# Two feature chunks of graph 0 as plain fp32 products, head weights loaded by feature chunk, and new engine programs

## The edit

Graph 0's chunks 0 and 1 become plain fp32 products of the loaded x and the loaded weights, with no split. The head weights are loaded in three parts that are the three chunks; the high and low parts are made by chunk, the low part of chunk 0 on VectorE (`w_low0`). `adj` and `consts` move from ScalarE's queue to SyncE's, behind the third x load. Products of ones: 9 ahead of the first `spread_a` stay, the 4, 2 and 2 ahead of features0 of graphs 0 and 1 and features2 of graph 0 go, 2 ahead of features1 of graph 0 are new. All four engine programs and all bank places are new.

```diff
--- before.py
+++ after.py
@@
-        ("spread_a", (0, 1, 2, 3)),
-        ("features0", (4, 5, 11, 12, 13, 33, 37, 40)),
-        ("features1", (6, 7, 18, 19, 20, 21, 23, 65)),
-        ("features2", (8, 9, 10, 17, 30, 31, 32, 67)),
-        ("scores1", (14, 15, 16, 24, 34, 36, 41, 74)),
+        ("spread_a", (0, 1, 5, 7)),
+        ("features0", (2, 4, 10, 12, 18, 19, 20, 22)),
+        ("features1", (3, 6, 8, 9, 11, 46, 78, 83)),
+        ("features2", (13, 14, 16, 23, 25, 26, 43, 44)),
+        ("scores1", (15, 17, 21, 30, 34, 35, 49, 71)),
...
-        ("x_hi", (0, 3, 9, 10, 13, 14, 16, 30)),
-        ("w_heads_hi", (1, 2, 5, 6)),
-        ("wh_out0", (4, 7, 18, 19, 20, 46, 55, 68)),
+        ("x_hi", (0, 2, 6, 7, 11, 18, 19, 22)),
+        ("w_heads_hi", (1, 3, 5)),
+        ("wh_out0", (4, 8, 14, 16, 24, 35, 50, 56)),
...
-        ("x_lo", (0, 4, 7, 8, 10, 11, 12, 20)),
+        ("x_lo", (0, 4, 7, 8, 10, 12, 13, 15)),
         ("split_a", (1,)),
-        ("fold_heads", (2, 3, 5, 6)),
-        ("masks", (9,)),
+        ("fold_heads", (2, 5, 9, 11)),
+        ("w_low0", (3,)),
+        ("masks", (6,)),
...
-        ("w_heads_lo", (0, 1, 2, 3)),
+        ("w_low1", (0,)),
+        ("w_low2", (1,)),
...
 FILL = {
     ("spread_a", 0): 9,
-    ("features0", 0): 4,
-    ("features0", 1): 2,
-    ("features2", 0): 2,
+    ("features1", 0): 2,
 }
...
             load_x(0)
-            for h in range(GH):
-                sp.dma_start(w_in[:, h, :, :], w_heads[h]).then_inc(s_win[h], 16)
-                if h == 1:
+            for c, part in enumerate((w_chunk0, w_chunk1, w_chunk2)):
+                sp.dma_start(w_in[:, :, chunk[c]], part).then_inc(s_win[c], 16)
+                if c == 0:
                     load_x(1)
             load_x(2)
+            sp.dma_start(adj_i[:, :], adj).then_inc(s_adj, 16)
+            sp.dma_start(const[:, :], consts).then_inc(s_const_in, 16)
             load_x(3)
...
             def features(g, c):
 
-                heads = -(-min((c + 1) * CW, HF) // F)
-                pe.wait_ge(s_xhi, g + 1)
-                if g == 0:
-                    pe.wait_ge(s_whi, heads)
+                cols = slice(c * CW, (c + 1) * CW)
+                if g == 0 and c < CH - 1:
+                    if c == 0:
+                        pe.wait_ge(s_xt[0], 16)
+                    pe.wait_ge(s_win[c], 16)
+                    dst = take(f"wh{c}", g)
+                    for k in range(KT):
+                        last = mm(dst[:, 0:CW], xt[:, g, k, :], w_in[:, k, cols], start=(k == 0), stop=(k == KT - 1))
+                    last.then_inc(s_whmm[c], 1)
+                    return
+                first = 0 if c == CH - 1 else 1
+                pe.wait_ge(s_xsplit, g + 1)
+                if g == first:
+                    pe.wait_ge(s_whi, c + 1)
                     if c == CH - 1:
                         pe.wait_ge(s_fold, 1)
...
-                if g == 0:
-                    pe.wait_ge(s_wlo, heads)
+                if g == first:
+                    pe.wait_ge(s_wlo[c], 1)
...
-                activation(w_hi[:, :, h * F:(h + 1) * F], w_in[:, h, :, :], ACT.Copy).then_inc(s_whi, 1)
+                activation(w_hi[:, :, chunk[h]], w_in[:, :, chunk[h]], ACT.Copy).then_inc(s_whi, 1)
...
+            def w_low0(_):
+                dve.wait_ge(s_whi, 1)
+                V.tensor_tensor(w_lo[:, :, chunk[0]], w_in[:, :, chunk[0]], w_hi[:, :, chunk[0]].bitcast(fp32),
+                                ALU.subtract).then_inc(s_wlo[0], 1)
...
             def fold_heads(h):
 
-                dve.wait_ge(s_win[h], 16)
+                for c in range(CH):
+                    if chunk[c].start < (h + 1) * F and chunk[c].stop > h * F:
+                        dve.wait_ge(s_win[c], 16)
...
-            def w_heads_lo(h):
-                pool.wait_ge(s_whi, h + 1)
-                P.tensor_tensor(w_lo[:, :, h * F:(h + 1) * F], w_in[:, h, :, :],
-                                w_hi[:, :, h * F:(h + 1) * F].bitcast(fp32), ALU.subtract).then_inc(s_wlo, 1)
+            def w_low(c):
+                pool.wait_ge(s_whi, c + 1)
+                P.tensor_tensor(w_lo[:, :, chunk[c]], w_in[:, :, chunk[c]], w_hi[:, :, chunk[c]].bitcast(fp32),
+                                ALU.subtract).then_inc(s_wlo[c], 1)
```

More of the change, by code:

```diff
@@ L11 @@
     "tensor": [
-        ("spread_a", (0, 1, 2, 3)),
[7 rows of a table removed]
-        ("features_out_a", (42, 45, 48, 70, 81, 87, 88, 106)),
-        ("features_out_b", (43, 46, 53, 71, 83, 91, 94, 108)),
[3 rows of a table removed]
[L25 to L30, removed]
[6 rows of a table removed]
@@ L37 @@
-        ("out_projection", (153, 154, 157, 171, 174, 183, 190, 191)),
+        ("spread_a", (0, 1, 5, 7)),
[7 rows of a table added]
+        ("features_out_a", (32, 47, 51, 64, 67, 89, 102, 118)),
+        ("features_out_b", (33, 48, 52, 65, 68, 91, 103, 119)),
[3 rows of a table added]
+        ("transpose_gat", (45, 70, 82, 90, 94, 107, 123, 137)),
+        ("ffn_up", (74, 93, 111, 139)),
+        ("ffn_down", (79, 80, 97, 98, 114, 115, 142, 143)),
+        ("transpose_x1", (99, 100, 109, 117, 127, 129, 154, 158)),
+        ("keys", (105, 125, 144, 162)),
@@ L38 @@
+        ("queries", (106, 124, 151, 164)),
[6 rows of a table added]
+        ("out_projection", (138, 145, 161, 167, 175, 185, 190, 191)),
     ],
     "scalar": [
-        ("x_hi", (0, 3, 9, 10, 13, 14, 16, 30)),
-        ("w_heads_hi", (1, 2, 5, 6)),
[10 rows of a table removed]
-        ("wo_out", (61, 62, 73, 100, 113, 120, 124, 138)),
[3 rows of a table removed]
[L56 to L60, removed]
@@ L61 @@
-        ("k_out", (140, 151, 169, 183)),
-        ("q_out", (148, 154, 172, 184)),
[4 rows of a table removed]
-        ("rb_out", (163, 165, 173, 185, 186, 192, 201, 202)),
+        ("x_hi", (0, 2, 6, 7, 11, 18, 19, 22)),
+        ("w_heads_hi", (1, 3, 5)),
[10 rows of a table added]
+        ("attn_hi", (41, 42, 43)),
+        ("wo_out", (45, 66, 71, 93, 95, 120, 132, 147)),
[3 rows of a table added]
+        ("exp_gat", (55, 94, 105, 110, 118, 133, 143, 157)),
+        ("gt_out", (75, 97, 109, 119, 125, 135, 149, 162)),
+        ("hidden_out", (102, 123, 140, 165)),
+        ("x1t_hi_out", (129, 131, 139, 145, 163, 164, 176, 179)),
@@ L68 @@
+        ("k_out", (134, 155, 168, 182)),
+        ("q_out", (137, 160, 174, 185)),
[3 rows of a table added]
+        ("rb_out", (148, 161, 170, 178, 186, 190, 196, 201)),
+        ("p3t_out0", (156, 158, 171, 177, 183, 193, 198, 200)),
     ],
     "vector": [
-        ("x_lo", (0, 4, 7, 8, 10, 11, 12, 20)),
+        ("x_lo", (0, 4, 7, 8, 10, 12, 13, 15)),
         ("split_a", (1,)),
-        ("fold_heads", (2, 3, 5, 6)),
-        ("masks", (9,)),
-        ("max1", (13, 15, 22, 27, 28, 32, 35, 54)),
-        ("fold_out", (14, 17, 19, 21)),
[3 rows of a table removed]
@@ L79 @@
-        ("late_masks", (30,)),
[18 rows of a table removed]
-        ("v_out", (154, 158, 162, 176, 207, 220, 222, 235)),
-        ("at_norm", (160, 167, 189, 208, 209, 227, 238, 240)),
[4 rows of a table removed]
-        ("final_norm", (196, 197, 202, 224, 229, 239, 249, 250)),
+        ("fold_heads", (2, 5, 9, 11)),
+        ("w_low0", (3,)),
+        ("masks", (6,)),
+        ("max1", (14, 17, 21, 27, 28, 30, 41, 55)),
+        ("fold_out", (16, 18, 20, 22)),
[6 rows of a table added]
+        ("late_masks", (38,)),
[11 rows of a table added]
+        ("v_out", (112, 150, 181, 182, 211, 213, 220, 230)),
[4 rows of a table added]
@@ L105 @@
+        ("at_norm", (149, 157, 194, 198, 217, 231, 237, 240)),
[4 rows of a table added]
+        ("final_norm", (158, 195, 205, 219, 229, 242, 250, 251)),
     ],
     "gpsimd": [
-        ("w_heads_lo", (0, 1, 2, 3)),
-        ("attn_lo", (4, 6, 8)),
-        ("gat_b2", (5, 9, 11, 17, 24, 26, 31, 34)),
-        ("x_beta", (7, 10, 12, 18, 23, 25, 32, 35)),
[4 rows of a table removed]
+        ("w_low1", (0,)),
+        ("w_low2", (1,)),
+        ("x_beta", (2, 8, 11, 14, 17, 24, 31, 38)),
+        ("gat_b2", (3, 7, 9, 12, 18, 26, 32, 37)),
+        ("attn_lo", (4, 5, 6)),
[4 rows of a table added]
@@ L118 @@
 BANKS = {
[11 rows of a table removed]
-    "gat": (7, 7, 0, 3, 7, 1, 3, 4),
[13 rows of a table removed]
-    "hid": (5, 4, 4, 6),
-    "k": (7, 6, 1, 2),
-    "q": (6, 4, 3, 5),
[11 rows of a table added]
+    "gat": (7, 3, 3, 2, 0, 7, 3, 5),
[13 rows of a table added]
+    "hid": (5, 2, 3, 6),
+    "k": (1, 6, 6, 2),
+    "q": (0, 2, 7, 7),
 }
@@ L199, in tile_places, with gat_then_attention_kernel @@
     return places
-def gat_then_attention_kernel(nc: bass.Bass, x_t0, x_t1, x_t2, x_t3, x, adj, consts, w_heads, a_heads, w_out, a_out, w_ffn, w_attn,
+def gat_then_attention_kernel(nc: bass.Bass, x_t0, x_t1, x_t2, x_t3, x, adj, consts, w_chunk0, w_chunk1, w_chunk2, a_heads, w_out, a_out, w_ffn, w_attn,
                               rows, bias_rows, out):
@@ L214, in gat_then_attention_kernel @@
     KT = F // 128
-    GH = w_heads.shape[0]
+    GH = 4
```

(29 more changed lines are left out.)

## What the kernel has to compute

```python
# layer 0: 4 heads, then one output head, both dense graph attention
Wh = einsum('bnf,hfo->bhno', x, W)            # [B,4,128,256]
e  = leaky_relu(Wh.a1[:, None] + Wh.a2[None]) # masked by adj
h  = elu(softmax(e) @ Wh)                     # heads side by side: 1024 columns
out = elu(gat_head(h, adj, W_out, a_out))
x = layernorm(x + layernorm(relu(out @ w1 + b1) @ w2 + b2 + out) * gamma + beta)
# layer 1: masked attention of 8 heads of 32, then Wo
x = layernorm(x + attention(x, adj, Wq, Wk, Wv) @ Wo.T + bo)
```

## Baseline

| quantity | value |
|---|---|
| time, median of 3 runs | 171.88 us (171.81 to 172.86) |
| the profiled execution's own time | 171.6 us |
| its span on the slowest core | 170.0 us (cores 169.1 to 170.0) |
| TensorE busy | 158.7 us (93%), 1177 instructions |
| ScalarE / VectorE / GpSimd busy | 119.3 / 109.4 / 40.3 us |
| TensorE busy, 6 to 10 and 10 to 14 us | 3.99 of 4.00, 3.44 of 4.00 us |
| TensorE busy, 14 to 50 us | 36.00 of 36.00 us |
| ScalarE busy, 30 to 50 us | 19.90 of 20.00 us |
| TensorE idle from 50 to 165 us | 3.75 us |
| chain that ended last, by engine | PE 75%, DVE 9%, issue 8%, ACT 3%, POOL 2% |
| granted TensorE clock while it works | 1.00 |

### Its profile

How to read it: one execution, slowest core, us unless ns; L and a number is a source line. 1 busy time by engine, 2 the same in 40 slices (tenths; PEclk the granted TensorE clock), 3 DMA queues, 4 the chain that set the end, 5 groups by cost and what they waited for, 6 DMA issues and landing times.

```text
span 170.0 us, 4554 instructions; the slowest of 8 cores (169.1 to 170.0 us)
## 1 busy us (share of the span) xinstructions
PE 158.7 (93%) x1177; PEld 134.7 (79%) x1177; DVE 109.4 (64%) x336; ACT 119.3 (70%) x417; POOL 40.3 (24%) x59
## 2 busy tenths in 40 slices
PE   5998999999999999999999899999899999998770
PEld 2577999999888889898888789798779778786640
DVE  1697249952576246339804973797998895779673
ACT  3344688999999999686525936577929959948700
POOL 0335000000000250622230774444422121011002
PEclk9999999999999999999999999999999999999997
DMA  3999997000000000000000000000000002000101
GB/s 110 245 308 251 301 190 224 0 4 0 2 0 4 2 0 6 0 0 0 4 0 0 4 0 6 0 0 0 6 0 6 0 2 96 0 6 31 37 31 62
DMA packets 4888, 8.22 MB, mean 48 GB/s; under 512 B 448, under 2 KB 3072, under 8 KB 4736
## 3 DMA queue, kind: packets, MB, share of 16 engines
q1 hardware_dynamic: 4496, 7.73, 16.0%
q10 hardware_dynamic: 368, 0.20, 0.7%
HBM read 6.89 MB, written 1.05 MB: 47 GB/s over the span
## 4 chain that ended last, share of the span: by engine, by line
PE 75%; DVE 9%; issue 8%; ACT 3%; POOL 2%; ACTq 1%; DVEq 1%; POOLq 0%
PE psum L506 17%; PE psum L494 8%; PE psum L449 4%; PE psum L442 4%; PE psum L445 4%; PE psum L643 3%; PE psum L615 3%; PE psum L543 3%; PE psum L552 2%; PE psum L635 2%; PE psum L474 2%; PE psum L482 2%; PE psum L571 2%; PE psum L527 2%; PE psum L573 2%
## 5 line engine op out<-in xcount | busy, mean ns | idle before, releaser
L506 PE MATMUL psum<-wout,em_all 128*128 128x258 f32 x128 | 30.0, 382 | 0.5 <-DVE em_all L941 0.5
L506 PEld LDWEIGHTS psum<-wout,em_all 128*128 128x128 f32 x128 | 23.5, 190 | 3.8 <-issue 0.7
L1116 POOL TENSOR_TENSOR rstd<-ve,neg_half 128x1 f32<-128x1 f32 x24 | 14.1, 591 | 51.7 <-DVE ve L972 51.6
L808 ACT ACTIVATE e_all<-psum,nb 128x128 f32<-128x128 f32 x64 | 22.7, 385 | 4.2 <-DVE nb L1024 4.2
L494 PE MATMUL psum<-p1t,wh 128*128 128x128 f32 x128 | 15.7, 276 | 0.1
L494 PEld LDWEIGHTS psum<-p1t,wh 128*128 128x128 f32 x128 | 15.0, 192 | 0.8 <-issue 0.6
L684 ACT ACTIVATE wh<-psum 128x344 f32<-128x344 f32 x24 | 10.5, 468 | 6.3 <-PE psum L449 6.3
L941 DVE SCALAR_TENSOR_TENSOR em_all<-em_all,psum 128x512 f32<-128x512 f32 x16 | 10.6, 682 | 6.3 <-ACT em_all L723 6.2
L808 ACT ACTIVATION_READ_ACCUMULATOR e_all<-psum,nb 128x1 f32 x64 | 14.4, 225 | 0.0
L442 PE MATMUL psum<-w_hi,xt_hi 128*128 128x344 f32 x48 | 13.3, 358 | 0.0
L701 ACT ACTIVATE e<-e,nm 128x128 f32<-128x128 f32 x32 | 12.6, 437 | 0.0
(11 more groups left out here) (130 smaller groups left out, 402.4 us busy)
## 6 DMA issues: line engine op xcount, KB each, us to landing
em_all<-w_heads SPq DMA_DIRECT2D x4, 256.0 KB, 5.9
wout<-w_out SPq DMA_DIRECT2D x1, 1024.0 KB, 10.9
xn<-x SPq DMA_DIRECT2D x1, 1024.0 KB, 18.2
out<-fin SPq DMA_DIRECT2D x8, 128.0 KB, 1.7
ffn_w<-w_ffn SPq DMA_DIRECT2D x1, 768.0 KB, 12.5
xt<-x_t SPq DMA_DIRECT2D x1, 512.0 KB, 7.6
gt<-w_attn SPq DMA_DIRECT2D x2, 256.0 KB, 11.7
row<-rows SPq DMA_DIRECT2D x1, 384.0 KB, 15.7
```

Of the source, the lines that this page charges most:

```text
L506: last = mm(dst, em[g % R_EM][:, t, :], wout[:, t, :], start=(t == 0), stop=(t == HT - 1))
L808: last = activation(e3[g % R_E3][:, i, :], tile(f"sc{r}", g)[:, t * N:(t + 1) * N], ACT.Exp, bias=nb3[g][:, i:i + 1], accum_out=sum3[g][:, ...
L1116: P.tensor_tensor(rstd[i][g][:, :], ve[i][g][:, :], neg_half[:, :], ALU.pow).then_inc(s_rstd[i], 1)
```

## Expected

TensorE sets the end, with weight preparation holding the first 14 us; a lead of 3.75 - 0.6 - 0.5 - 0.45 = 2.2 us, of which 2.1 us arrives, gives 169.8 us, between 168.0 and 172.0.

## On the chip

The edit saved 0.57% of the run time.

| | before | after |
|---|---|---|
| median of 20 runs | 172.09 us | 171.25 us |
| ratio of the runs, 95% interval | | 0.9943 (0.9926 to 0.9961) |
| the profiled execution's own time | 171.6 us | 171.21 us |
| its span on the slowest core | 170.0 us (core 7) | 169.6 us (core 6) |
| TensorE busy | 158.7 us | 158.8 us |

The change makes the kernel 0.57% faster: 0.9943 of 172.09 us is 0.98 us less. About a fifth of a percent on each side is uncertain. The profiled execution of before was 0.5 us faster than its median, that of after lay at its median, so the two traces show only 0.4 us of it.

The account below looks back on a forecast made before the run.

Parts of the forecast that it names:

- The main mechanism: First 14 us: weight preparation holds TensorE; plain chunks need no split, so chunk 0 can start at 7 us.
- a full TensorE hands a lead on: Behind the prologue: TensorE idles only 3.75 us from 50 to 165 us, so 2.1 us of lead should arrive.
- the strongest way to a slower kernel: Behind the prologue: ScalarE holds the softmax, or late masks stop VectorE; 173.8 us; slower by over 1% given 0.11.
- The price of a plain chunk: Graph 0's chunks 0 and 1: 1.25 us each against 0.96 us split, adding 0.6 us of TensorE work.
- the sum of the lead at the end of the prologue: End of prologue: 3.75 - 0.6 - 0.5 - 0.45 = 2.2 us ahead of the kernel before.
- the waits on chunk loads and the two products of ones: Prologue allowances taken off the lead: 0.5 us for chunk-load waits, 0.45 us for the new products of ones.
- the 3.75 us counted as lost: Prologue of the kernel before: 3.3 us in waits and products of ones by 13.86 us, then 0.45 us more.
- the way to a slower kernel, ahead of the folding: Masks, their loads landing later, stop VectorE ahead of folding; lead and 2 us more lost; 173.8 us.
- The order behind the prologue: After the prologue: the same work in another order, little to win or lose.

## Afterwards

### Why the size was wrong and the direction right

The forecast was 2.1 us faster and the kernel became 0.98 us faster (171.25 us against 172.09, ratio 0.9943). The main mechanism was right: TensorE sets the end, the split of graph 0 held the start, and plain products of the loads shorten it. With the changed kernel put back to split products for graph 0 the ratio was 1.0028 (1.0005 to 1.0051), so in the new order the plain products are worth 0.85%, 1.46 us, which is more than the whole gain. The rest of the change is 0.28% slower than the kernel before when it stands without them. How that splits between the loads by chunk, the later loads of `adj` and `consts`, the fewer products of ones and the new order was not tried. The gain is half of the forecast because the lead behind the start was overestimated: the second plain chunk came late, VectorE's mask step was held by GpSimd, and the kernel before was read on its slowest core.

- That a full TensorE hands a lead on was right. In kernels with the new programs the time from the first scores of graph 0 to the last matmul is 141.2 to 141.5 us, also where the first scores start at 22.6 us and at 25.4. ScalarE, named in the forecast as the strongest way to a slower kernel, took nothing of a lead back. Moving the masks back on VectorE brought the first scores 0.58 us forward and the last matmul 0.57 us.
- The price of a plain chunk, forecast as 1.25 us from products of 258 columns, was near where TensorE runs at full rate, on five of the eight cores: four instructions that start 0.29 us apart, 1.16 us. A chunk is two products, one for each 128-row half, and each is two instructions of 344 columns. Since 0.29 us is about 688 columns at 2.4 GHz, an instruction is two passes and a product four. The Trainium skill, FP8 and Floating Point Precision, TensorE Precision Notes, has four passes for true fp32, and this trace agrees. On the other three cores, the slowest one among them, matmuls still ran at the 1.2 GHz level, by their spacing of 0.57 us, and chunk 0 took 2.6 us from its first start to its last end, where core 1 took 1.4.
- The step that failed is the sum of the lead at the end of the prologue: 2.2 us forecast, 0.2 us measured on the mean of the cores (in an execution of before that was 0.5 us under its median, so that in a median one it may be some tenths more). It was wrong in three terms. First, the waits on chunk loads and the two products of ones were put at 0.95 us. A plain chunk 0 started at 7.0 could end at 8.25, and graph 0's chunk 1 starts at 9.8, so this took 1.55 us. ScalarE can read chunk 1's load from 9.5 us on in the mean; most of the rest is the three cores where chunk 0 took 2.6 us. Second, nothing was set aside for VectorE's masks. They waited for `consts` and then for GpSimd, and graph 2's chunk 1 started at 14.8 us with TensorE free at about 14.2. Third, the 3.75 us counted as lost in the kernel before to waits and products of ones were read from one core, its slowest, which is 0.7 us behind the mean where 11 chunks are done (22.44 against 21.73 us without the scores). There the matmuls of the start still ran at the 1.2 GHz level: the eight spread instructions took 2.04 us, which the forecast took for their price, where core 6 took 1.17. Together 0.6 + 0.7 + 0.7 = 2.0 us, which is what was missing. The kernel before, its slowest core:

```profile
6.01 2.04 PE L459 MATMUL psum<-a_pick 64*128 64x256 f32 x8
...
9.31 1.14 PE L442 MATMUL psum<-w_hi,xt_hi 128*128 128x344 f32 x2
```

- The masks' price was tried: with VectorE's mask step moved behind the low parts of graphs 2 and 3 the ratio was 0.9903 (0.9882 to 0.9923), 0.7 us below the changed kernel. The forecast named the masks only as the way to a slower kernel, ahead of the folding. They did stop VectorE, and cost a third of the forecast lead, but it was graph 2's low part that TensorE missed; the score columns came in time.
- The late load of `consts` doesn't explain that wait by itself; by the rows, most of it is GpSimd. On core 1 of the changed kernel `consts` had landed at 11.6 us, and TensorE was free for graph 2's chunk 1 at 13.4. But the cast of the identity took 1.70 us, and it ended when GpSimd's low parts of the chunks did, at 13.2 us; the like cast of `adj` right behind took 0.21 us:

```profile
9.95 3.25 POOL L1104 TENSOR_TENSOR w_lo<-em_all,w_hi 128x688 fp32r<-128x688 f32 x2 [9.25 <-ACT w_hi L679]
11.59 1.70 DVE L878 CAST ident_bf<-const 128x128 bf16<-128x128 f32 x1 [1.03 <-DMA const<-consts]
13.21 0.21 DVE L880 CAST adj_f<-adj_i 128x128 f32<-128x128 int32 x1
...
13.67 0.75 DVE L872 TENSOR_TENSOR xt_lo<-xt,xt_hi 128x256 fp32r<-128x256 f32 x2
...
14.34 0.56 PE L455 MATMUL psum<-w_hi,xt_hi 128*128 128x344 f32 x2 [0.91 <-DVE xt_lo L872]
```

  On all eight cores the low part of graph 2's x starts 0.3 to 0.5 us after GpSimd has ended. Had the casts taken 0.2 us each, it would have been ready before TensorE on seven of them, an estimate from these rows; no run kept GpSimd out. The Trainium skill, SBUF — State Buffer, Who interferes with whom, says that a VectorE cast in a two-port fast mode and a GpSimd instruction block each other on a shared pair of ports, each for its whole length. The rows agree: on core 1 GpSimd's second instruction ran from 11.58 to 13.20 us, the cast from 11.59 to 13.29. With the masks moved back, it was the low part of graph 2's x that waited for GpSimd: the subtractions for graphs 2 and 3 took 1.96 us together on core 1, where two take 0.75 when GpSimd is idle. So that kernel, too, still had a wait of 0.31 us there.
- The order behind the prologue was put at no gain. It gives 0.3 us in the traces (0.54 us at the last matmul, less 0.2 at 22 us). Which of its steps does this was not tried. The remaining 0.4 us between these traces and the medians fits the profiled execution of before, which was 0.5 us under its median.
- Neither half of the change works alone: only the new programs and banks (1.0068) made the kernel 0.68% slower, only the new code (1.0169) 1.69% slower. In the second, the old order let TensorE stand 3.93 us between the two plain chunks. The forecast, which priced the code and took the order as neutral, would have fitted neither.

### What to carry to other kernels

Where one engine is full from the prologue to the end, price the prologue instruction by instruction up to the first one behind which nothing waits, and take each operand's landing time from the bytes queued ahead of it: a lead at the first step is lost at the next operand that is late. Read the start on all cores and not only on the slowest, since the rate there differs from core to core. When a load is moved back in a queue, look at which in-order engine will stop for it and what stands behind that stop: here a step that was needed at 22 us held one that was needed at 14. Look also at what another engine does at the time to which the step has moved: here it was a cast of 0.2 us that took up to 1.7 us beside GpSimd.

### What was not expected of the hardware

- The profile's granted clock reads 1.00 from 2 to 14 us on core 6 of the changed kernel, and yet four instructions of 344 columns take 2.63 us from 7.31 us on, where core 1 needs 1.40 us. There the spacing of the matmuls (0.57 us against 0.29) shows the 1.2 GHz level; the granted clock of that stretch does not.
- In the kernel with the masks moved, core 5 waited 1.61 us for its first chunk and the granted clock fell: 0.65 from 8 to 10 us, 0.50 from 10 to 12, and 1.00 again from 12. Here both signs agree: chunk 0 took 2.11 us, and the instructions of both plain chunks start 0.57 us apart up to 12 us (columns: window, busy us of each engine, granted clock, DMA share, GB/s).

```profile
6.00:8.00 2.00, 0.44 (x4) 0.23 (x3) 0.00 (x0) 0.00 (x1) 0.00 (x0) 1.00 0.93 258
8.00:10.00 2.00, 1.95 (x5) 1.02 (x6) 1.92 (x9) 1.25 (x3) 0.00 (x0) 0.65 0.88 262
10.00:12.00 2.00, 2.00 (x6) 1.16 (x5) 2.00 (x10) 1.81 (x3) 1.14 (x1) 0.50 0.99 277
12.00:14.00 2.00, 2.00 (x11) 1.49 (x9) 0.89 (x3) 0.97 (x4) 2.00 (x2) 1.00 0.98 303
```
